# One exponential instruction over both heads for the third unit of each head pair

**Profiler page.** How to read it: one execution, slowest core, us unless ns; L and a number is a source line. 1 busy time by engine, 2 the same in 40 slices (tenths; PEclk the granted TensorE clock), 3 DMA queues, 4 the chain that set the end, 5 groups by cost and what they waited for, 6 DMA issues and landing times. The chain is left out here.

```text
span 3310.6 us, 58134 instructions
## 1 busy us (share of the span) xinstructions
PE 2614.9 (79%) x19328; PEld 1541.2 (47%) x19328; DVE 2210.8 (67%) x6730; ACT 1536.8 (46%) x2717; POOL 848.0 (26%) x1276
## 2 busy tenths in 40 slices
PE   5885878777588999996788869957676568887896
PEld 2332555555463444443233347836565423333684
DVE  4345756666776676666887846656677678885664
ACT  2432443332344555552566646634343236665663
POOL 0002000000000000001666446243322246654633
PEclk9897889999698999998898969976677679987898
DMA  4002000000000000001333203310000033330333
GB/s 184 0 0 73 0 0 1 0 0 0 0 0 1 0 0 0 0 0 39 78 78 69 50 16 103 83 51 1 0 0 0 10 75 71 78 78 4 96 90 88
DMA packets 114983, 117.43 MB, mean 35 GB/s; under 512 B 15409, under 2 KB 103985, under 8 KB 112689
## 3 DMA queue, kind: packets, MB, share of 16 engines
q1 hardware_dynamic: 104880, 96.78, 11.2%
q0 software_dynamic: 8192, 16.79, 1.8%
q10 hardware_dynamic: 1728, 1.57, 0.2%
HBM read 60.82 MB, written 53.74 MB: 35 GB/s over the span
## 5 line engine op out<-in xcount | busy, mean ns | idle before, releaser
L1360 DVE CUSTOM_DVE_ANT_0 bank<-bank,late 128x512 f32<-128x512 f32 (+3 forms) x1024 | 472.3, 523 | 105.1 <-PE bank L1719 102.5
L1563 ACT ACTIVATE attn_weights<-bank 128x512 f32<-128x512 f32 (+1 forms) x768 | 362.9, 524 | 183.3 <-PE bank L1760 180.0
L1451 POOL TENSOR_SCALAR attn_xr<-x,attn_outer_mean_var,attn_outer_rstd 128x128 f32<-128x128 f32 x64 | 50.6, 793 | 1124.4 <-DVE attn_outer_rstd L295 1124.4
L1484 POOL TENSOR_SCALAR_AFFINE_SELECT attn_weights<-attn_weights 128x256 f32<-128x256 f32 x512 | 202.0, 407 | 297.2 <-ACT attn_weights L1563 293.1
L1760 PE MATMUL bank<-attn_stack 50*128 50x512 bf16 (+3 forms) x1024 | 184.6, 327 | 73.2 <-ACT attn_weights L1563 44.1
L1128 ACT ACTIVATE taylor_weights<-bank,consts 128x1024 f32<-128x1024 f32 (+1 forms) x192 | 176.3, 969 | 111.7 <-PE bank L1188 111.7
L1785 PE MATMUL bank<-attn_weights,attn_vals 128*32 128x512 f32 (+3 forms) x2048 | 210.8, 512 | 3.1 <-DVE attn_turned L1352 3.1
L1065 DVE SCALAR_TENSOR_TENSOR taylor_weights<-taylor_weights,early 128x1024 f32<-128x1024 f32 (+1 forms) x192 | 191.9, 1042 | 6.3 <-ACT taylor_weights L1128 2.5
L1078 DVE RECIPROCAL taylor_den<-taylor_den 128x512 f32<-128x512 f32 x32 | 107.3, 3353 | 124.5 <-ACT taylor_den L1134 124.5
L2097 DVE TENSOR_TENSOR moe_prod<-bank,moe_gate 128x384 f32<-128x384 f32 x184 | 102.6, 558 | 126.8 <-ACT moe_gate L2200 123.6
L1719 PE MATMUL bank<-attn_stack 48*128 48x512 bf16 (+3 forms) x1024 | 149.0, 329 | 26.4 <-DVE attn_biggest L1360 19.9
(11 more groups left out here) (448 smaller groups left out, 6031.3 us busy)
## 6 DMA issues: line engine op xcount, KB each, us to landing
moe_xin<-slot_rows_in SPq DMA_DIRECT2D x184, 64.0 KB
slot_rows_out<-moe_result SPq DMA_DIRECT2D x184, 64.0 KB
attn_scratch<-attn_parts SPq DMA_DIRECT2D x60, 192.0 KB
attn_stack<-attn_scratch SPq DMA_DIRECT2D x28, 384.0 KB
attn_stack<-attn_scratch SPq DMA_DIRECT2D x36, 288.0 KB
attn_scratch<-attn_parts SPq DMA_DIRECT2D x60, 128.0 KB
attn_stack<-attn_max_rows SPq DMA_DIRECT2D x256, 2.0 KB
slot_rows_in<-zero SPq DMA_DIRECT2D x2, 1984.0 KB, 14.9
```

The source lines that it names most:

```text
L1360: last = nc.vector.tensor_tensor_reduce(rows[:, e, c:c + n], rows[:, e, c:c + n], w("attn_future")[:, 512 - n:512], -1.0, 3e38, ALU.add, A ...
L1484: last = nc.gpsimd.affine_select(own, own, [[0, 2], [1, P]], ALU.is_ge, 0.0, base=0, channel_multiplier=-1)
L1563: nc.scalar.activation(weights[:, p % SLOTS, e, FLAT[u]:FLAT[u] + USED[u]], p_score[:, e, 0:USED[u]], ACT.Exp, scale=SCALE).then_inc(weigh ...
```

**Old kernel.**

| what | value |
|---|---|
| median of 3 runs | 3313.5 us (3310.45 to 3317.43) |
| profiled execution, its own time | 3312.3 us |
| its span | 3310.6 us |
| TensorE matmul busy | 2614.9 us (79%) |
| VectorE busy | 2210.8 us (67%) |
| ScalarE busy | 1536.8 us (46%) |
| GpSimd busy | 848.0 us (26%) |
| exponentials (L1563) | 768 instructions, 362.9 us |
| idle time of TensorE before score matmuls (L1760) | 73.2 us, 44.1 us of it ended by exponentials |
| mean over twelve 40 us stretches inside attention (1600 to 1880 and 2800 to 3000 us) | TensorE 34.21, VectorE 33.59, ScalarE 25.60, GpSimd 24.36 us busy |

**Reference program.**

```python
def _attention(x, wq, wk, wv, wo):
    q = (x @ wq).reshape(B, S, HEADS, HEAD_DIM).transpose(0, 2, 1, 3)
    k = (x @ wk).reshape(B, S, HEADS, HEAD_DIM).transpose(0, 2, 1, 3)
    v = (x @ wv).reshape(B, S, HEADS, HEAD_DIM).transpose(0, 2, 1, 3)
    q = q * cos + _rotate_half(q) * sin
    k = k * cos + _rotate_half(k) * sin
    scores = jnp.einsum('bhqd,bhkd->bhqk', q, k) * scale
    scores = jnp.where(causal, -jnp.inf, scores)
    attn = jax.nn.softmax(scores, axis=-1)
    out = jnp.einsum('bhqk,bhkd->bhqd', attn, v)
    return out.transpose(0, 2, 1, 3).reshape(B, S, EMBED) @ wo
```

**Patch.** For the first two units of a pair nothing changes. For the third, ScalarE waits for the scores of both heads and does one instruction over 2 x 256 columns, which counts two on `weight_ready` when it ends.

```diff
-                    for e in range(2):
-                        act.wait_ge(score_done, 2 * unit(s, p, u) - 1 + e)
-                        nc.scalar.activation(weights[:, p % SLOTS, e, FLAT[u]:FLAT[u] + USED[u]], p_score[:, e, 0:USED[u]],
-                                             ACT.Exp, scale=SCALE).then_inc(weight_ready, 1)
+                    if u < 2:
+                        for e in range(2):
+                            act.wait_ge(score_done, 2 * unit(s, p, u) - 1 + e)
+                            nc.scalar.activation(weights[:, p % SLOTS, e, FLAT[u]:FLAT[u] + USED[u]], p_score[:, e, 0:USED[u]],
+                                                 ACT.Exp, scale=SCALE).then_inc(weight_ready, 1)
+                    else:
+                        act.wait_ge(score_done, 2 * unit(s, p, u))
+                        nc.scalar.activation(weights[:, p % SLOTS, :, FLAT[u]:FLAT[u] + USED[u]], p_score[:, :, 0:USED[u]],
+                                             ACT.Exp, scale=SCALE).then_inc(weight_ready, 2)
```

**Effect.** About level: a run takes 0.17% more time than it did.

Over 22 runs of each kernel the median went from 3311.47 to 3316.75 us. The ratio is 1.0017 (95% interval 1.0009 to 1.0025), which is 3 to 8 us on 3311: a small loss, clear of noise.

What follows compares the result with a forecast made beforehand. No single engine was taken as full; the order of work around the score bank sets the pace. Of at most 27 us from odd pairs, a fifth reaches the end: 5 us slower, 3318.5 us, range 3308 to 3334 us.

Steps and rivals of the forecast that it cites:

- The saved instruction is worth 0.06 us a pair and ScalarE has room for it.: Third unit's exponentials on ScalarE: one run takes 0.60 us against 0.66 us for two, a saving worth little.
- Even pairs cost nothing, as 0.86 us of weighted sums cover the exponentials.: Behind the third unit's scores in even pairs: TensorE's sums last to about 1765.13 us, exponentials end at 1765.03, no cost.
- In each of 64 odd pairs the next scores come 0.43 us later, 27 us at most.: Odd pairs' next scores: 0.21 us wait, 0.60 us exponentials, 0.15 us more, 0.96 us instead of 0.53 us.
- Most of it is absorbed where TensorE waits for VectorE's split; a fifth reaches the end, 5 us.: Soon after odd pairs: a later start only shortens TensorE's wait for the split of the maxima; 5 us of 27 remain.
- the spot the forecast named: TensorE's wait for VectorE's split of the maxima, 0.45 us at 1761.21 us, said to be only shortened by later starts.
- Where the clock is low the slack is smaller.: Stretches at a low clock: less slack to absorb the odd pairs' delay; no separate size given.

**Why the prediction was right, and which terms were not.**

The main cause of the loss: in odd head pairs TensorE has no weighted sums between the third unit's scores and the next pair's first scores, only 0.39 us of other scores, and one exponential run over both heads starts later and gives the first head's score bank back later. At the full clock this handover, counted to the first head's scores, grew from 0.84 to 1.17 us in pair 1, from 0.83 to 1.14 us in pair 3 and from 1.45 to 1.61 us in pair 7 of each sequence (eight pairs, counted from 0). With the change in the odd pairs alone the ratio to before was 1.0032 (1.0020 to 1.0044), in the even pairs alone 1.0004 (0.9990 to 1.0018), and doing the run twice in the odd pairs made it 1.0081 (1.0057 to 1.0104). How much of the loss comes directly and how much by way of a lower mean clock (0.865 with the odd pairs alone, 0.869 before) was not separated.

- *The saved instruction is worth 0.06 us a pair and ScalarE has room for it.* Right: 596 ns for one run against 0.66 us for two, and no gain at the end.
- *Even pairs cost nothing, as 0.86 us of weighted sums cover the exponentials.* No cost is to be seen: the handover of pair 0 stayed at 1.22 us in every kernel, and the next scores start without a wait. The interval of the even pairs alone reaches to 1.0018.
- *In each of 64 odd pairs the next scores come 0.43 us later, 27 us at most.* The mechanism is right, the size is not. The wait for the second head's scores was put at 0.21 us, from a pair that ran at a granted clock of 0.50; at the full clock it is 0.10 us (exponentials 0.40 instead of 0.30 us behind the scores), so a handover grows by 0.32 us. And not all odd pairs lack cover: behind pair 5's third unit TensorE projects a later sequence, and that handover stayed at 2.19 us in six of eight sequences (in the last two, with nothing left to project, it grew from 1.30 and 0.85 to 1.61 us in the first attention block). At the full clock a sequence thus gets 0.33 + 0.31 + 0.16 = 0.80 us, sixteen of them about 13 us, half of what was forecast.
- *Most of it is absorbed where TensorE waits for VectorE's split; a fifth reaches the end, 5 us.* Right for one place of three. Behind pair 7 the wait takes up all of it: it went from 0.45 to 0.28 us at the spot the forecast named, and at the full clock the next pair 0's third unit follows pair 7's after 6.12 to 6.13 us in both kernels. In pairs 1 and 3 something else makes the cost smaller than the handover: the second head's scores had to wait for the second exponential before the change too. In pair 3 the scores of both heads end 1.54 us behind the third unit's start where it was 1.40 us, and the next pair's third unit comes after 4.70 us where it was 4.57 us, so 0.13 us go on unabsorbed. Behind pair 1 it is 0.16 us in some sequences (3.98 to 4.14 us) and nothing in others (4.33 us in both). At the full clock 0.13 to 0.29 of the 0.80 us are thus left.
- *Where the clock is low the slack is smaller.* The traces point that way behind pair 7. There a stretch from VectorE's first row maxima of one pair to those of the next, in the view of windows (stretch and its length, busy time of TensorE, its weight loads, VectorE, ScalarE and GpSimd, granted clock, DMA share, GB/s), before:

```profile
1807.36:1812.73 5.37, 5.37 (x56) 2.65 (x54) 3.90 (x17) 2.61 (x6) 4.08 (x8) 0.82 0.66 144
```

The same stretch in the same view after:

```profile
1807.30:1812.83 5.53, 5.53 (x60) 2.69 (x54) 3.91 (x17) 2.80 (x6) 4.07 (x8) 0.83 0.64 140
```

At a mean granted clock of 0.82 and 0.83 it lasts 0.16 us longer; the same pair at the full clock took 4.42 us in both kernels, in other sequences. TensorE is busy for all of it, so pair 7's 0.16 us are not taken up. With 0.13 to 0.29 us for each of 16 sequences, and up to 0.16 us more where the clock is low behind pair 7, one gets an estimate of 2 to 7 us; the medians differ by 5.3 us. How the loss is shared between the two levels of the clock was not measured, since the stretches at a low clock lie elsewhere in each execution. So the size came out by luck, from two errors that went against each other: the 27 us of handovers were about twice too much, and the fifth that was to be left about half of what was left (5.3 of 13 us).

A second thing may give time back. In some sequences TensorE waits for the DMA that writes the row maxima into the stack. The view of waits before (us in total, times, longest):

```profile
PE bank L1760 <- DMA attn_stack<-attn_max_rows: 21.7, 12, 3.3
```

The same view of the kernel that holds the bank for a second run in the odd pairs:

```profile
PE bank L1767 <- DMA attn_stack<-attn_max_rows: 3.0, 3, 1.3
```

Its handovers are the longest, and 18.7 us of waiting are gone in this trace. That is one trace of each kernel: with the change itself these waits were still 21.4 us, and with the odd pairs alone 12.6 us. So that the later handovers save these waits is not shown, and it does not bear on the measured loss.

**What to carry to other kernels.**

Before one long instruction takes the place of two short ones, look at what each of the two released: here 0.06 us of ScalarE, an engine with a third of its time to spare, was paid for with half a buffer that came free some 0.3 us later (0.10 us for the later start, 0.22 us for the longer run). Ask for each place in the loop whether the waiting engine has other work just then, for the same edit showed no loss in the even pairs and a loss in the odd ones. And count a delay to the work that all parts of a buffer release, not to the first part: here the first head's scores came 0.32 us later and the work behind both heads' scores 0.14 us.

The Trainium skill (Perfetto Trace Analysis, Matmuls) advises that independent matmul groups rotate through different PSUM banks, so that emptying one overlaps with filling the next; here the two heads' banks were that rotation, and waiting for both heads took it away, which the wait of 0.61 us in place of 0.30 us at pair 3 shows.

**What was not expected.**

Where the granted clock is full and no wait for a DMA comes on top, the same handover repeats to 0.01 us from sequence to sequence, while whole executions lie up to 20 us apart. The traces hold few large pieces that differ from one to the next: waits of up to 3.6 us for the row maxima's DMA, and stretches at a granted clock of about 0.6 (0.61 from 1815 to 1820 us before), which lie in other sequences in each trace. That these make up the scatter is not shown. Matching stretches of two traces told where a loss of 0.2% arises, which two ends could not; its size took the medians of 22 executions.
